# The halves of a tile's key latents, one quarter of a tile sooner in the third stage

## The edit

Both halves of the key latents move up one quarter: on ScalarE from behind `sum_high` of quarter 2 to behind that of quarter 1, on VectorE from behind `sum_low` of quarter 3 to behind that of quarter 2. The instructions, their waits and their data stay as they are.

```diff
@@ scalar, body
                         if not at_end(g, t):
                             sum_high(*after(g, t), q)
-                        if q == 2 and t < 2:
+                        if q == 1 and t < 2:
                             latents_high(g, t + 2)
-                        if q == 2 and t >= 2 and not (isinstance(g, int) and g == G - 1):
+                        if q == 1 and t >= 2 and not (isinstance(g, int) and g == G - 1):
                             latents_high(g + 1, t - 2)
@@ vector, body
                             sum_low(*after(g, t), q)
-                        if q == 3 and t < 2:
+                        if q == 2 and t < 2:
                             latents_low(g, t + 2)
-                        if q == 3 and t >= 2 and not (isinstance(g, int) and g == G - 1):
+                        if q == 2 and t >= 2 and not (isinstance(g, int) and g == G - 1):
                             latents_low(g + 1, t - 2)
```

## The computation

```python
value = (norm_kv @ W_dv).reshape(B, S, NH, VD)
out = jnp.einsum('bhqk,bhkd->bhqd', attn, value)
out = out.transpose(0, 2, 1, 3).reshape(B, S, NH * VD)
x = x + out @ W_o
h = _rmsnorm(_layernorm(x), rms_weight)
logits = ht @ router_w
sh = jax.nn.silu(ht @ sw_gate) * (ht @ sw_up) @ sw_down
```

## Where the time went without the edit

| | us |
|---|---|
| three executions | 2080.14, 2081.51, 2078.71 (median 2080.14) |
| the profiled execution | 2078.36, its span 2076.5 |
| TensorE busy in the span | 1810.3 (87%) |
| VectorE busy | 1055.8 (51%) |
| ScalarE busy | 823.9 (40%) |
| mean granted clock of TensorE | 0.955 of full speed |
| `latents_high` (L1474), 32 times | 0.620 each |
| `latents_low` (L1583), 32 times | 0.681 each |

### Its profile

How to read it: one execution, slowest core, us unless ns; L and a number is a source line. 1 busy time by engine, 2 the same in 40 slices (tenths; PEclk the granted TensorE clock), 3 DMA queues, 4 the chain that set the end, 5 groups by cost and what they waited for, 6 DMA issues and landing times. The chain is left out here.

```text
span 2076.5 us, 33633 instructions
## 1 busy us (share of the span) xinstructions
PE 1810.3 (87%) x11572; PEld 1390.1 (67%) x11573; DVE 1055.8 (51%) x2197; ACT 823.9 (40%) x1471; POOL 500.3 (24%) x432
## 2 busy tenths in 40 slices
PE   5999998599999999959999999999842798899885
PEld 4777775587777778727777777877632565566653
DVE  6776774447776666764444345344349422222221
ACT  5776674445545545342332232232134132222221
POOL 4222321023332233310000000000015244444443
PEclk9999999899999999979999999999976899999998
DMA  3221231401111111263343344144042244544443
GB/s 127 76 82 66 78 114 56 133 22 66 45 56 56 45 66 40 87 202 82 87 113 97 77 117 117 38 117 118 21 181 118 56 87 85 90 85 88 91 86 61
DMA packets 95422, 178.08 MB, mean 86 GB/s; under 512 B 8976, under 2 KB 28176, under 8 KB 92944
## 3 DMA queue, kind: packets, MB, share of 16 engines
q1 hardware_dynamic: 79248, 139.73, 21.0%
q0 software_dynamic: 16128, 37.76, 10.0%
HBM read 114.02 MB, written 63.44 MB: 85 GB/s over the span
## 5 line engine op out<-in xcount | busy, mean ns | idle before, releaser
L1588 DVE TENSOR_TENSOR lv_oT<-lv_pv,lv_oT 128x512 fp32r<-128x512 f32 x128 | 88.1, 690 | 267.3 <-ACT lv_oT L1478 264.5
L1478 ACT CAST lv_oT<-lv_pv 128x512 fp32r<-128x512 f32 x128 | 75.2, 588 | 355.2 <-PE lv_pv L1740 355.2
L113 PE MATMUL lv_out<-lv_wvo,lv_oT 128*128 128x512 f32 x512 | 205.7, 402 | 9.2 <-DVE lv_x L1598 8.6
L115 PE MATMUL lv_out<-lv_wvo,lv_oT 128*128 128x512 f32 x512 | 204.0, 399 | 0.0
L114 PE MATMUL lv_out<-lv_wvo,lv_oT 128*128 128x512 f32 x512 | 203.3, 397 | 0.0
L1440 POOL COPY front<-lv_x 128x512 f32<-128x512 f32 x32 | 18.6, 617 | 579.6 <-DMA out<-front 499.0
L1949 POOL DMA_INDIRECT out<-ex_y,ex_to_row x72 | 114.4, 1589 | 165.2 <-DMA out<-ex_y,ex_to_row 123.4
L2227 PE MATMUL ex_y_ps<-ex_wd,ex_aT 128*128 x288 | 141.0, 613 | 9.0 <-issue 8.4
L2153 DVE TENSOR_TENSOR ex_gated<-ex_gu_ps,ex_gated 128x256 f32<-128x256 f32 x72 | 30.6, 425 | 203.9 <-ACT ex_gated L2010 203.9
L113 PE MATMUL ex_gu_ps<-ex_wgu,ex_hT 128*128 x288 | 120.7, 419 | 3.5 <-DVE ex_hT L2148 2.1
L113 PEld LDWEIGHTS lv_out<-lv_wvo,lv_oT 128*128 128x128 f32 x512 | 97.9, 191 | 36.2 <-issue 15.2
(11 more groups left out here) (322 smaller groups left out, 4564.0 us busy)
## 6 DMA issues: line engine op xcount, KB each, us to landing
lv_probs<-probs SPq DMA_DIRECT2D x96, 256.0 KB, 3.9
probs<-ls_parts SPq DMA_DIRECT2D x64, 256.0 KB, 2.1
front<-in_x SPq DMA_DIRECT2D x8, 1024.0 KB, 5.2
xa_xres<-in_x SPq DMA_DIRECT2D x8, 1024.0 KB, 5.1
front<-x SPq DMA_DIRECT2D x8, 1024.0 KB, 5.7
lv_xres<-x SPq DMA_DIRECT2D x8, 1024.0 KB, 7.9
h<-front SPq DMA_DIRECT2D x8, 1024.0 KB, 4.3
ex_wgu<-in_ex_Wgu SPq DMA_DIRECT2D x8, 1024.0 KB, 14.9
```

The costliest lines, as they stand in the source:

```text
L113: nc.tensor.matmul(out, a[0], b[0], start=first, stop=False)
L115: return nc.tensor.matmul(out, a[1], b[0], start=False, stop=last)
L1478: nc.scalar.copy(oT[0][:, t % 2, :, b * S:(b + 1) * S], pv_ps[b % 2][:, :].rearrange("p (h q) -> p h q", h=NH)).then_inc(s["o_hi"], 1)
L1588: nc.vector.tensor_tensor(oT[1][part], pv_ps[b % 2][:, :].rearrange("p (h q) -> p h q", h=NH), oT[0][part].bitcast(F32), ALU.subtract).the ...
```

## A guess before measuring

TensorE was taken to set the third stage's pace; of 7.7 us of waits for the low latents, under 1 us in all would be gained, giving 2079.6 us, range 2075.5 to 2083.0 us.

## On the chip

The edit hardly moved the run time (+0.18%).

The changed kernel takes 2083.32 us (median of 18 runs, 2080.75 to 2086.26) against 2080.14 us (18 runs) before. The ratio is 1.0018, with a 95% interval of 1.0010 to 1.0025: it is slower, by 2.1 to 5.2 us. This ratio, and those further down, is worked out from all the runs, and so differs a little from that of the medians (1.0015 here).

What follows compares the result with a forecast made beforehand.

Steps and rivals of the forecast that it cites:

- the wait for the latents: TensorE between first and second tile of a group, third stage: six waits, 7.7 us removable at most, nearly none gained.
- The step that failed: VectorE at that tile boundary: the same instructions precede the residual sum, so it still ends near 1218.38; under 1 us gained.
- the transposes have time for late scales: ScalarE gets the scales 0.7 us later, but the transposes needing them come behind a whole quarter of projection.
- The clock: TensorE behind this wait: 3.4 us at 0.52 speed costs about 1.6 us; without such stretches, up to 10 us back, 2070 us.
- The way to a slower time that the prediction named: Half-clock stretches in groups that had none, plus late scales and high latents: about 1.6 us a group, 2086 us; chance 0.08.

## Review

### Why the prediction was wrong

**That the wait for the latents is worth at most 7.7 us and none of it would be gained** was right. The weighted matmul ran ahead of the wait, and TensorE then waited for the residual sum in place of the latents: 21.1 us over the kernel against 8.6 before, while the wait for the latents fell from 10.1 to 2.5 us.

**The step that failed** is "the same instructions stand before the residual sum, so that sum still ends near 1218.38". It counted VectorE's own instructions and left out what the residual sum waits for. The sum of a group's first tile overwrites the buffer that ScalarE is normalising for the group before, and so waits for the first of the four normalising calls. In the profile before, that call had ended 0.59 us ahead of the sum's start, and no idle time was put down to it. With the low latents ahead of the scales, the scales ended 0.85 us later, counted from the low sum of quarter 2 (3.61 against 2.76 us); the normalising call of 0.81 us then ended at 1218.40 us and the residual sum began at 1218.49, after 0.24 us of idle time. The sizes fit: with 0.09 us from the call's end to the sum's start, the spare time before was about 0.50 us, and 0.85 less 0.50 is the 0.35 us by which the sum came later. TensorE, which had nothing else to do, took the delay in full.

**The main cause of the loss is this chain: scales later, normalising later, residual sum later.** From VectorE's low sum of quarter 2 to the residual sum of a group's first tile, 4.60 us became 4.94 us at five boundaries of the third stage, 1.7 us in all in the profiled executions, of the 3.2 us between the medians (2083.32 against 2080.14; interval 2.1 to 5.2 us). Cutting the chain while leaving the order of the change, by letting ScalarE normalise from GpSimd's copy, brought the ratio to 0.9994 (0.9984 to 1.0005) and that stretch to 4.60 to 4.62 us; the same edit on the kernel before gave 1.0001. Putting the low latents behind the scales brought the stretch to 4.49 to 4.50 us, and the ratio to 0.9985 (0.9976 to 0.9995). The move of the low half alone cost 0.13% (0.05 to 0.22%), so the high half on ScalarE isn't needed for the loss.

**The other 1.5 us between the medians have no cause shown.** At the stage's last such boundary the first tile grew by 0.65 us, but ahead of that low sum: GpSimd's copy fell on four of the scale instructions there and on three before. In two other kernels, which left the order of VectorE untouched, the first tiles of groups 2 to 7 came out 0.4 and 0.5 us longer in all than in the profile before, so part of the 0.65 us may be chance. Cutting the chain took the ratio from 1.0018 to 0.9994, which is more than 1.7 us, but the two intervals allow for a step as small as 1 us.

**That the transposes have time for late scales** was right: TensorE's wait for the normalised rows was 9.6 us, once, before and after. The scales came 0.85 us later, where 0.7 us was expected. The mistake was to ask only for this reader of what they release. The normalising has a second dependent, the write over its input.

**The clock** was named as what could spoil the sum, in both directions. The gain that was held possible, up to 10 us over six groups, counted a stretch at half clock in every group; the profile before has three, which is 4.8 us at 1.6 us each. In the two profiles there were five such stretches after the change against three before, 1.6 us each. But the low half alone lost time at a mean granted clock of 0.9485 against 0.9484, with one slow stretch; the changed kernel with TensorE's weighted matmul held back, so that its idle time was cut in two again, had five; and the kernel before with that matmul moved behind the projection, so that the idle time was in one piece, had three. That the change brings more of them isn't shown by these counts of single executions. Whether some of the 1.5 us that the chain leaves unexplained is theirs stays open, as the clocks of the runs before, other than the profiled one, aren't on record for this comparison.

**The way to a slower time that the prediction named**, slow clock and late scales, named the late scales, but not the way by which they cost, and it priced them together with slow stretches that aren't shown to be the change's. It was given a chance of 0.08.

The Trainium skill, TensorE: Matmul & The Clock Gate, under "Wait — 56ns, not 53.3ns?", gives matmuls of 512 columns a start-to-start time of 426.7 ns cold and 215.7 ns warm; the rows here show 0.43 us inside the slow stretches (1.2 GHz), in agreement, and 0.23 us outside (2.4 GHz), a little more than the page has, and for this kernel the measurement decides. TensorE in the kernel before, outside a slow stretch and inside one:

```profile
1215.70 0.39 PE L113 MATMUL lv_out<-lv_wvo,lv_oT 128*128 128x512 f32 x1
1215.92 0.39 PE L114 MATMUL lv_out<-lv_wvo,lv_oT 128*128 128x512 f32 x1
...
1219.45 0.63 PE L113 MATMUL lv_out<-lv_wvo,lv_oT 128*128 128x512 f32 x1
1219.88 0.63 PE L114 MATMUL lv_out<-lv_wvo,lv_oT 128*128 128x512 f32 x1
```

The same page, under "What's actually happening", says that the monitor behind the clock gate is free-running and isn't reset by the kernel. That nearly equal idle times were followed by a slow stretch in one group and not in the next (2.08 us and 2.12 us in groups 5 and 6 after the change) agrees with it; no run here shows the monitor itself.

### What to carry to other kernels

Moving an instruction ahead of another on a full engine delays everything that hangs on the other, also through other engines: before counting on "the same work stands before it", list the semaphores that the late instruction waits for, the ones against overwriting among them, and their distance to ending last. A wait that doesn't show in a profile may be a few tenths of a microsecond from showing: here it had about 0.5 us to spare, and the instruction that it waits for came 0.85 us later. A tile's length can also move by some tenths with where another engine's work falls, so compare the stretch in which the order was changed, and not only the tile. When a wait is only going to be replaced by another, the order to try is the one in which the urgent producer keeps its place and the moved work goes into the gap behind it, as the low latents behind the scales did.

### What the runs showed of the hardware

The slow stretches seem to go with how TensorE's idle time is cut, but not in the way that was expected. In the eight profiles, the boundaries of groups 2 to 7 with a longest idle piece of TensorE of over 1.1 us were followed by a stretch at half clock in 23 of 40 cases: 11 of the 20 with a piece of up to 1.6 us, and 12 of the 20 with a longer one, up to 2.2 us. So among these the length of the piece makes no difference that can be seen. The eight boundaries with a longest piece of 0.7 to 0.9 us (all six with the low latents put behind the scales, and the last group in two kernels that have them in their old place) were followed by none, and neither were the eight of group 1, with pieces of 0.5 to 1.0 us. Six of these are from one execution, and boundaries of one execution needn't be independent of each other. The kernel with the low latents behind the scales was 0.15% faster than the kernel before (0.05 to 0.24%); three slow stretches fewer at 1.6 us and 0.5 us from its first tiles would be 5.3 us, against 3.9 us between the medians, but the two were not timed apart.

VectorE's small instructions on 128x4 elements took 0.16 us, and 0.47 to 0.54 us while GpSimd copied 128x512 blocks (1210.66 to 1212.95 us in the kernel before). Four such instructions took 1.4 us more at that boundary, where VectorE is the late engine; in group 1, where the copy didn't fall into the scales, all of them took 0.16 us, and the way to the low sum of quarter 2 took 8.0 us in place of 9.4. That the copy is the cause was not tested by a run.
